# One level of Strassen's algorithm in the last product of a graph layer

**Trace summary.** How to read it: one execution, slowest core, us unless ns; L and a number is a source line. 1 busy time by engine, 2 the same in 40 slices (tenths; PEclk the granted TensorE clock), 3 DMA queues, 4 the chain that set the end, 5 groups by cost and what they waited for, 6 DMA issues and landing times.

```text
span 171.2 us, 2042 instructions
## 1 busy us (share of the span) xinstructions
PE 166.3 (97%) x727; PEld 136.6 (80%) x727; DVE 89.4 (52%) x190; ACT 76.8 (45%) x144; POOL 30.2 (18%) x55
## 2 busy tenths in 40 slices
PE   6999999999999999999999999999999999999992
PEld 5678888888888888876788888888888888999991
DVE  1598888889988879944235051214523337100022
ACT  2947888889888847822516121221232222100000
POOL 5242455554445630000000000000000000000000
PEclk9999999999999999999999999999999999999999
DMA  5999999999992000000015920000600004000014
GB/s 163 401 403 409 404 410 413 411 411 402 405 241 67 0 0 2 0 0 4 0 35 154 411 83 0 4 0 0 245 0 0 4 0 184 0 0 0 0 39 185
DMA packets 8567, 25.20 MB, mean 147 GB/s; under 512 B 899, under 2 KB 2179, under 8 KB 8557
## 3 DMA queue, kind: packets, MB, share of 16 engines
q1 hardware_dynamic: 8125, 24.38, 38.4%
q10 hardware_dynamic: 432, 0.69, 1.1%
HBM read 22.14 MB, written 2.77 MB: 146 GB/s over the span
## 4 chain that ended last, share of the span: by engine, by line
PE 94%; DMA 3%; DVE 1%; SPq 0%; issue 0%; DVEq 0%
PE bank L647 47%; PE bank L699 45%; DMA AT<-in_adj_t_dram 3%; PE bank L706 1%; DVE y_out L588 0%; DVE S L445 0%; SPq L232 0%; SPq L222 0%; DVEq L444 0%
## 5 line engine op out<-in xcount | busy, mean ns | idle before, releaser
L647 PE MATMUL bank<-g,ring 128*128 128x512 f32 (+2 forms) x352 | 80.4, 390 | 0.0
L647 PEld LDWEIGHTS bank<-g,ring 128*128 128x128 f32 (+2 forms) x352 | 64.6, 184 | 15.8 <-issue 0.4
L699 PE MATMUL bank<-ring,z 128*128 128x512 f32 (+3 forms) x256 | 56.1, 380 | 0.0
L699 PEld LDWEIGHTS bank<-ring,z 128*128 128x128 f32 (+1 forms) x256 | 48.2, 188 | 7.7
L387 ACT CAST ring<-AT 128x512 fp32r<-128x512 f32 (+2 forms) x33 | 18.2, 570 | 41.0 <-PE bank L699 41.0
L565 DVE TENSOR_TENSOR ring<-AT,ring 128x512 fp32r<-128x512 f32 (+2 forms) x30 | 18.2, 625 | 32.1 <-ACT ring L387 25.7
L699 PE MATMUL bank<-z,ring 128*128 128x512 f32 x96 | 22.0, 390 | 0.0
L699 PEld LDWEIGHTS bank<-z,ring 128*128 128x128 f32 x96 | 18.0, 188 | 3.8
L300 POOL TENSOR_TENSOR power<-base,neg_half 128x2 f32<-128x2 f32 (+1 forms) x11 | 13.5, 1225 | 10.1 <-DVE base L476 10.1
L588 DVE TENSOR_TENSOR y_out<-bank,x_res 128x512 f32<-128x512 f32 (+1 forms) x8 | 5.0, 658 | 18.5 <-PE bank L699 18.5
L392 ACT ACTIVATE z<-bank,d_scale 128x512 fp32r<-128x512 f32 (+1 forms) x12 | 7.4, 697 | 13.8 <-PE bank L647 13.5
(11 more groups left out here) (59 smaller groups left out, 66.4 us busy)
## 6 DMA issues: line engine op xcount, KB each, us to landing
S<-in_adj_dram SPq DMA_DIRECT2D x9, 677.0 KB, 8.1
AT<-in_adj_t_dram SPq DMA_DIRECT2D x9, 677.0 KB, 9.3
x_in<-in_x_dram SPq DMA_DIRECT2D x11, 256.0 KB, 6.7
x_res<-in_x_t_dram SPq DMA_DIRECT2D x1, 1940.0 KB, 7.7
out_t_dram<-y_out SPq DMA_DIRECT2D x4, 256.0 KB, 2.2
out_t_dram<-y_out SPq DMA_DIRECT2D x4, 229.0 KB, 2.0
x_res_n<-in_x_dram SPq DMA_DIRECT2D x1, 768.0 KB, 9.2
out_n_dram<-y_out_n SPq DMA_DIRECT2D x3, 256.0 KB, 2.1
```

Source lines behind the costliest of these rows:

```text
L647: return nc.tensor.matmul(dst, stationary, rhs[0:r, parts[1], :], start=first, stop=final)
L699: last = nc.tensor.matmul(out_bank(group, j), stationary, moving, start=k == 0 and parts == (0, 0), stop=k == FULL and parts == ways[-1])
```

**Timings so far.**

| | before |
|---|---|
| time, median of 3 | 172.94 us |
| span of the profiled execution | 171.2 us |
| PE matmul busy | 166.3 us (97%), 727 matmuls |
| VectorE busy | 89.4 us (52%) |
| ScalarE busy | 76.8 us (45%) |
| GpSimd busy | 30.2 us (18%), all of it before 101 us |
| mean granted TensorE clock | 0.998 of full speed |
| PE busy from 101.00 to 155.00 us | 54.00 of 54.00 us |

**Reference program.**

```python
def reference(x, adj):                      # x 1354 x 512, adj 1354 x 1354, float32
    def layer(h, A):
        a = (A + A.T) * 0.5
        a = a + eye(1354)
        deg = sum(a, axis=1)
        dinv = where(deg > 0, deg ** (-0.5), 0)
        a = dinv[:, None] * a * dinv[None, :]
        return (adj @ a) @ h
    h = maximum(layernorm(x), 0)
    return x + layer(h, adj)
```

**Patch.** The third stage is computed in another way for 1024 of the 1354 output nodes. The first 1280 inner nodes and the 512 features are halved each way, and the seven products of one level of Strassen's algorithm (in the form with sums S1 to S4 of quarters of `AT` and T1 to T4 of quarters of `z`) take the place of eight. Each product has 5 inner blocks, 2 blocks of 128 features and 512 output nodes. The other 330 output nodes, computed first, and the tail of 74 inner nodes stay plain products. S1 to S4 (20 operations of 128 x 512 elements), T3 and T4 (5 operations of 128 x 1280) and three sums with the first product are made on GpSimd; T1 and T2 (5 operations of 128 x 1280) and the other sums on VectorE. All 1354 output columns now come out transposed, and `x_res` becomes the accumulator of the results. In the diff, cut to its core, `HB` is 5 and `HALF` 256; the heads of the pieces and of T are copied by ScalarE in PE's order, with `copy_p1` before the fifth head of P6.

```diff
@@ -43,11 +41,22 @@
...
+    HALF = D // 2
+    M1, M2 = slice(0, PIECE), slice(PIECE, 2 * PIECE)
+    CLASSIC = 0
+    P1 = CLASSIC + NB
+    P2 = P1 + HB
+    P6 = P2 + HB
+    TAIL_11 = P6 + HB
+    P7 = TAIL_11 + 1
+    TAIL_2 = P7 + HB
+    P4 = TAIL_2 + 1
+    P5 = P4 + HB
+    TAIL_12 = P5 + HB
+    P3 = TAIL_12 + 1
+    NPIECES = P3 + HB
+    BLOCK_ORDER = ((0, 1), (2,), (3, 4))
     REST_EARLY = 3 * P
     AROWS = 6
     XBUFS = 3
@@ -333,6 +370,71 @@
...
+            def make_s1(k):
+                nc.gpsimd.tensor_tensor(AT[:, k, M2], AT[:, k, M2], AT[:, HB + k, M2], ALU.add).then_inc(s1_made, 1)
+            def make_s2(k):
+                pool.wait_ge(s1_made, k + 1)
+                pool.wait_ge(rests, C_THIRD + P1 + k + 1)
+                nc.gpsimd.tensor_tensor(AT[:, k, M1], AT[:, k, M2], AT[:, k, M1], ALU.subtract).then_inc(s2_made, 1)
+            def make_s4(k):
+                pool.wait_ge(s2_made, k + 1)
+                pool.wait_ge(rests, C_THIRD + P2 + k + 1)
+                nc.gpsimd.tensor_tensor(AT[:, HB + k, M1], AT[:, HB + k, M1], AT[:, k, M1],
+                                        ALU.subtract).then_inc(s4_made, 1)
+            def make_s3(k):
+                pool.wait_ge(s4_made, k + 1)
+                pool.wait_ge(rests, C_THIRD + P6 + k + 1)
+                nc.gpsimd.tensor_tensor(AT[:, k, M1], AT[:, HB + k, M2], AT[:, k, M1], ALU.subtract).then_inc(s3_made, 1)
+            def make_t3():
+                pool.wait_ge(drained, NB)
+                pool.wait_ge(chunk_used, C_THIRD - 1)
+                t3 = t_sum[:, 2]
+                nc.gpsimd.tensor_tensor(t3, half_of_z(1, 1, 0), half_of_z(0, 1, 0), ALU.subtract).then_inc(t3_step, 1)
+                pool.wait_ge(t3_step, 1)
+                nc.gpsimd.tensor_tensor(t3, t3, half_of_z(1, 1, 1), ALU.add).then_inc(t3_step, 1)
+                pool.wait_ge(t3_step, 2)
+                nc.gpsimd.tensor_tensor(t3, t3, half_of_z(0, 1, 1), ALU.subtract).then_inc(t3_step, 1)
+            def make_t4():
+                pool.wait_ge(t2_step, 2)
+                t4 = t_sum[:, 3]
+                nc.gpsimd.tensor_tensor(t4, half_of_z(1, 0, 0), t_sum[:, 1], ALU.subtract).then_inc(t4_step, 1)
+                pool.wait_ge(t4_step, 1)
+                nc.gpsimd.tensor_tensor(t4, t4, half_of_z(1, 0, 1), ALU.add).then_inc(t4_step, 1)
+            def add_p1(j0, cols):
+                nc.gpsimd.tensor_tensor(x_res[:, j0:j0 + 2, cols], x_res[:, j0:j0 + 2, cols], p1_copy[:, :, :],
+                                        ALU.add).then_inc(p1_added, 1)
+            def subtract_tails():
+                pool.wait_ge(rests, C_THIRD + TAIL_11 + 1)
+                nc.gpsimd.tensor_tensor(AT[:, X, M1], AT[:, X, M1], AT[:, X, M2],
+                                        ALU.subtract).then_inc(tail_difference, 1)
+                nc.gpsimd.tensor_tensor(AT[0:MIX, Y, M1], AT[0:MIX, Y, M1], AT[0:MIX, Y, M2],
+                                        ALU.subtract).then_inc(tail_difference, 1)
+            pool.wait_ge(row_summed, 2 * NB + 2)
+            for k in range(HB):
+                make_s1(k)
+            make_t3()
+            for k in range(HB):
+                make_s2(k)
+            for k in range(HB):
+                make_s4(k)
+            make_t4()
+            for k in range(HB):
+                make_s3(k)
+            pool.wait_ge(res_done, 16)
+            pool.wait_ge(p1_copied, 2)
+            add_p1(2, M1)
+            add_p1(2, M2)
+            subtract_tails()
+            add_p1(0, M2)
         @block.scalar
         def _(act):
             def x_moments(b):
...
+            def head_t(dst, t):
+                nc.scalar.copy(dst[:, 0], t_sum[:, t]).then_inc(t_head, 1)
+            def copy_p1():
+                for j in range(2):
+                    act.wait_ge(p1_done, j + 1)
+                    nc.scalar.copy(p1_copy[:, j, :], bank[j][:, :]).then_inc(p1_copied, 1)
...
+            act.wait_ge(t3_step, 3)
+            head_t(t_odd, 2)
+            for k in range(HB - 1):
+                head_p6(k)
+            copy_p1()
+            head_p6(HB - 1)
@@ -558,15 +731,26 @@
...
+            def rest_t(dst, t, count):
+                dve.wait_ge(t_head, count)
+                nc.vector.tensor_tensor(dst[:, 1], t_sum[:, t], dst[:, 0].bitcast(f32), ALU.subtract).then_inc(t_ready, 1)
+            def add_bank(src, j, cols, signal):
+                return nc.vector.tensor_tensor(x_res[:, j, cols], x_res[:, j, cols], src, ALU.add).then_inc(signal, 1)
             def z_rest(i, src, so_far):
...
+            rest_tail_piece(CLASSIC + X, slice(LOC, N))
+            dve.wait_ge(t1_step, 1)
+            nc.vector.tensor_tensor(t1, t1, half_of_z(0, 1, 1), ALU.add).then_inc(t1_step, 1)
+            rest_piece(P1, 0, M1)
+            dve.wait_ge(t1_step, 2)
+            nc.vector.tensor_tensor(t1, t1, half_of_z(0, 0, 1), ALU.subtract).then_inc(t1_step, 1)
+            rest_piece(P1 + 1, 1, M1)
+            dve.wait_ge(t1_step, 3)
+            nc.vector.tensor_tensor(t2, half_of_z(1, 1, 0), t1, ALU.subtract).then_inc(t2_step, 1)
+            rest_piece(P1 + 2, 2, M1)
+            dve.wait_ge(t2_step, 1)
+            nc.vector.tensor_tensor(t2, t2, half_of_z(1, 1, 1), ALU.add).then_inc(t2_step, 1)
+            rest_piece(P1 + 3, 3, M1)
+            rest_piece(P1 + 4, 4, M1)
+            rest_t(t_even, 1, 1)
+            rest_piece(P2, HB, M1)
+            rest_piece(P2 + 1, HB + 1, M1)
+            rest_piece(P2 + 2, HB + 2, M1)
+            dve.wait_ge(res_done, 16)
+            for j in range(DB):
+                dve.wait_ge(classic_done, j + 1)
+                add_bank(bank[4 + j][:, 0:HIC], j, slice(LOC, N), result)
+            rest_piece(P2 + 3, HB + 3, M1)
+            rest_piece(P2 + 4, HB + 4, M1)
+            rest_t(t_odd, 2, 2)
+            for k in range(HB):
+                rest_piece(P6 + k, k, M1)
+            rest_tail_piece(TAIL_11, M1)
+            for k in range(HB):
+                rest_piece(P7 + k, k, M1)
+            rest_tail_piece(TAIL_2, M2)
+            rest_piece(P4, HB, M2)
+            for j in range(2):
+                dve.wait_ge(p6_done, j + 1)
+                dve.wait_ge(p1_added, 1)
+                add_bank(bank[2 + j][:, :], 2 + j, M1, p6_added)
+            rest_piece(P4 + 1, HB + 1, M2)
+            for j in range(2):
+                dve.wait_ge(c11_done, j + 1)
+                add_bank(bank[j][:, :], j, M1, result)
+            rest_t(t_even, 3, 3)
+            for k in range(2, HB):
+                rest_piece(P4 + k, HB + k, M2)
+            rest_piece(P5, 0, M2)
+            rest_piece(P5 + 1, 1, M2)
+            for j in range(2):
+                dve.wait_ge(p7_done, j + 1)
+                dve.wait_ge(p1_added, 2)
+                add_bank(bank[2 + j][:, :], 2 + j, M2, p7_added)
+            rest_piece(P5 + 2, 2, M2)
+            rest_t(t_odd, 0, 4)
+            rest_piece(P5 + 3, 3, M2)
+            rest_piece(P5 + 4, 4, M2)
+            rest_tail_piece(TAIL_12, M1)
+            rest_piece(P3, HB, M1)
+            rest_piece(P3 + 1, HB + 1, M1)
+            for j in range(2):
+                dve.wait_ge(c21_done, j + 1)
+                dve.wait_ge(p1_added, 3)
+                add_bank(bank[2 + j][:, :], j, M2, result)
+            for k in range(2, HB):
+                rest_piece(P3 + k, HB + k, M1)
+            for j in range(2):
+                dve.wait_ge(p5_done, j + 1)
+                dve.wait_ge(p7_added, j + 1)
+                add_bank(bank[4 + j][:, :], 2 + j, M2, result)
+            for j in range(2):
+                dve.wait_ge(c12_done, j + 1)
+                dve.wait_ge(p6_added, j + 1)
+                add_bank(bank[4 + j][:, :], 2 + j, M1, result)
@@ -687,18 +927,48 @@
...
+            def with_full_block(dst, q, w, stationary, first, final, reopened=False):
+                moving = piece(q)
+                for parts in ((0, 0), (0, 1), (1, 0)):
+                    last = nc.tensor.matmul(dst, stationary(parts[0]), moving[:, parts[1], 0:w],
+                                            start=first and parts == (0, 0), stop=final and parts == (1, 0),
+                                            skip_group_check=reopened)
...
+            def strassen(at_bank, q0, of_z, opens, done, free=None):
+                for ks in BLOCK_ORDER:
+                    wait_piece(q0 + ks[-1])
+                    for j in range(2):
+                        if free is not None and ks[0] == 0:
+                            pe.wait_ge(free, j + 1)
+                        for k in ks:
+                            last = with_full_block(bank[at_bank + j][:, :], q0 + k, PIECE,
+                                                   lambda part, j=j, k=k: of_z(k, j, part), opens and k == 0,
+                                                   done is not None and k == HB - 1, not opens)
+                            if k == HB - 1:
+                                if done is not None:
```

(239 more changed lines are left out.)

1 line of the change is left out of this document (added).

**After the run.** Run time went up by 16.9%.

The changed kernel takes 202.51 us (median of 4 runs, 201.54 to 202.89) against 172.93 us before: a ratio of 1.1695 (95% interval 1.1665 to 1.1724), 29.6 us slower. The forecast was 185 us, slower, with a range up to 194 us: the direction holds, the size does not. The profiled execution has a span of 200.6 us against 171.2 us.

A forecast was written before the change was run, and what follows sets the result against it. The prediction took TensorE to bound the third stage, busy without a gap from 101 to 155 us. A delay of 15 us against 2 us of net gain gave 185 us, range 172 to 194, with chance 0.79 of slower.

The forecast's parts named there:

- TensorE's own work falls by 5.1 us, less about 3 us for the copy of the first product and the reused banks: Third stage: narrower matmuls save TensorE 5.6 us, two more cost 0.5 us; copy and bank waits return about 3 us.
- a 330-wide matmul, put at 170 ns: Third stage, TensorE: about 170 ns by the slope from 512 columns (232 ns) and 458 columns (214 ns).
- GpSimd and VectorE exclude each other: Third stage: GpSimd operations and VectorE's two-input operations run in turns; read from 370 ns alone becoming 830 ns beside VectorE.
- A delay of P7 by 15 us: Third stage, product P7: turns between GpSimd and VectorE make it start at about 150 us instead of 135.
- about 60 us of turns: From z's completion (about 92 us) to P7's sum: GpSimd's 34 us and VectorE's 27 us in turns, with some overlap.
- four sums beside the 25 large operations: GpSimd's work in the third stage as counted by the prediction: 25 large operations and four sums.
- the GpSimd signal that the prediction named: The first `p1_added`, GpSimd's signal for a sum, which P7's banks wait for through `p6_added`.
- The strongest way to the other side, 171 us if the exclusion were short: Exclusion holds briefly, GpSimd keeps its 34 us, TensorE waits only for sums: 171 us; chance of any faster result 0.17.

**Why the direction was right and the size wrong.**

The forecast was 185 us, between 172 and 194; the kernel took 202.51 us. The main cause: GpSimd's sums and VectorE's two-input operations exclude each other, so that work meant to run in parallel runs in turns. VectorE's 512-element subtraction took 1235 ns instead of 687 ns in the mean, and the pieces and sums that TensorE waits for came late. It is shown by three runs. With all GpSimd sums one column wide and every wait kept, the kernel took 170.91 us. With sums of full size that nobody waits for, it took 201.54 us, like the whole change (202.51 us). With the sums moved to VectorE it took 179.34 us. A fourth, with GpSimd's first sums released later (194.43 us), shows that these also held up a VectorE operation with a single tensor input, at a cost of 8 us.

The sum of the loss, in spans. With one-column sums the third stage began at 90.35 us, the fourth of the seven products, P7, at 133.7 us, and the span was 169.1 us. With the whole change the stage began at 98.3 us and P7 at 163.2 us, 29.5 us later, and P7 itself took 9.2 us instead of 7.2 us on a slower clock. 29.5 + 2.0 = 31.5 us, and 169.1 + 31.5 = 200.6 us, the span measured. The 29.5 us are 8.0 us before the stage and 21.5 us in it.

Point by point:

- **TensorE's own work falls by 5.1 us, less about 3 us for the copy of the first product and the reused banks: right in the net, partly by luck.** With one-column sums the span fell by 2.1 us, as the forecast 5.1 - 3. But a 330-wide matmul, put at 170 ns by a slope through two wider ones, costs 155 ns, which is 1.9 us more of gain over 128 of them. The sum then gives 7.0 us, so that about 5 us were given back and not 3. The waits on record are 2.6 us of that (1.3, 0.5 and 0.8); the rest was not traced to a cause.
- **GpSimd and VectorE exclude each other: right.** It was read from a single pair of rows, a small GpSimd operation of the first stage that took 0.83 us instead of 0.37 us and ended with the VectorE operation beside it. The Trainium skill states the same ("SBUF — State Buffer", section "Who interferes with whom"): a VectorE instruction with two inputs in SBUF contends with a GpSimd instruction that reads SBUF, and the lock between them is exclusive. The trace agrees, with 1.53 us per pair in S3 against 0.69 and 1.09 us alone, but for an overlap of about 0.25 us per pair.
- **A delay of P7 by 15 us: the term that was mis-sized. It is 29.5 us.** Its first part, 8.0 us, was left out altogether. The prediction counted GpSimd's work only from the completion of z on, and the five S1 operations, which start at 61.3 us, long before that, were put at nothing without a reason. But S1 is released when the last row sums are ready, which is just when VectorE makes the operands of the last block that TensorE needs to end the first stage. One VectorE operation of 0.54 us took 6.17 us there, TensorE stood for 5.3 us, and a slower clock cost 2.7 us more. With S1 released later, and nothing else changed, the kernel took 194.43 us, 8.1 us less.
- **The second part, 21.5 us against 15 us.** The forecast put about 60 us of turns between the completion of z and the sum that P7 waits for, so that P7 would start 58 us after z. From the completion of z (100.0 us) to P7's start (163.2 us) it is 63 us, 5.2 us more; the other 1.3 us are that P7 would have come at 133.7 us, not 135. That 63 is so near to 58 is in part luck: GpSimd had its sum ready after 53 us. What was missed is that GpSimd does not stop there. Four more operations follow in its queue (the forecast counted four sums beside the 25 large operations, there are five) and take turns with the VectorE operations that stand ahead of P7's sum. The timeline of the changed kernel, 153 to 163 us:

```profile
153.22 2.62 POOL L410 TENSOR_TENSOR x_res<-x_res,p_copy 128x1024 f32<-128x1024 f32 x1
...
153.74 4.33 DVE L737 TENSOR_TENSOR ring<-AT,ring 128x512 fp32r<-128x512 f32 x2
155.81 1.71 POOL L415 TENSOR_TENSOR AT<-AT 128x512 f32<-128x512 f32 x1
157.48 1.71 POOL L417 TENSOR_TENSOR AT<-AT 94x512 f32<-94x512 f32 x1
...
157.99 3.87 DVE L694 SCALAR_TENSOR_TENSOR ring<-ring,minus_rests,AT 94x512 fp32r<-94x512 f32 x1
159.15 2.17 POOL L410 TENSOR_TENSOR x_res<-x_res,p_copy 128x1024 f32<-128x1024 f32 x1
161.79 0.68 DVE L737 TENSOR_TENSOR ring<-AT,ring 128x512 fp32r<-128x512 f32 x1
162.39 1.27 DVE L753 TENSOR_TENSOR x_res<-x_res,bank 128x512 f32<-128x512 f32 x2
```

  GpSimd had the sum for P7 ready at 153.3 us (2.62 us from 150.65 us on). VectorE came to use it at 162.4 us, 1.1 us after GpSimd's last operation had ended. The four VectorE operations from 153.74 us to there took 8.65 us, where without company (0.69 us each, 0.74 us for the 94-row one) they would take 2.8 us: by this estimate the late GpSimd operations cost P7 some 6 us. No run took them away alone. So the gate was VectorE's queue, not the GpSimd signal that the prediction named; with every wait for a GpSimd sum after S1 taken away TensorE still stood for 11.4 us before P7.
- **The slower clock after TensorE's long waits was in no term of the sum.** In the 12.6 us in which TensorE stood, the granted clock was 0.63 in the mean, and 0.81 in the 11.6 us after it; P7's 30 matmuls took 9.2 us instead of 7.2 us.
- **The strongest way to the other side, 171 us if the exclusion were short, did not happen.** It is close to what the kernel took with sums of one column, 170.91 us, but by another way: there GpSimd's work was left out, not merely hidden.

**What to carry to other kernels.**

Before moving elementwise work to GpSimd, add its time to VectorE's wherever both have two inputs in SBUF: here they were nearly one resource (1.53 us per pair against 0.69 and 1.09 us alone), and VectorE's own operations took the longer time whether or not anyone waited for GpSimd. Count everything in GpSimd's queue, also what is needed late and what is released early, and look at what VectorE does at the moment of release. An algorithm that trades 30 matmuls for sums has to be paid from the idle time of VectorE that is really there, in time for the next product.

**What was not expected of the hardware.**

- Who goes next is not always by turns. In S3 the two alternated, one operation each per 1.5 us. At the end of the first stage a VectorE operation with one tensor input (tensor_scalar, 0.54 us) stayed open through five GpSimd operations, 6.17 us. And the first S2 operation, for which S1's 1.09 us is the measure, stayed open for 7.02 us from 113.97 us on: VectorE ran sums and subtractions without a pause until 119.84 us, and the GpSimd operation ended 1.15 us after that. What decides who waits, and why an operation with one tensor input was held out at all, was not tested.
- VectorE's additions with one input from PSUM were not held up: four of 330 elements at 130.09 to 131.80 us, beside GpSimd's S4 (128.08 to 132.17 us), took 484 ns in the mean, against 491 ns in the run with one-column sums. The same section of the Trainium skill says that a VectorE instruction with at most one SBUF input, outside its two-port modes, does not contend with GpSimd; these rows agree.
- A weight load is recorded with 188 to 194 ns, yet pairs of load and 330-wide matmul followed each other every 155 ns (18.56 us for 120). The recorded length of a load is no lower bound on the spacing.
